# Turned strips, eight 32-column adds on VectorE, and column registers loaded together, in a GNN kernel

**Profile.** The page is one execution under the profiler, slowest core; times in us unless marked ns, Lnnn a source line. Parts: engine busy times, 40 slices in busy tenths (PEclk is TensorE's granted clock), DMA queues, the critical chain, the costliest instruction groups (busy, mean ns, idle before and its releaser), DMA issues.

```text
span 3664.1 us, 45867 instructions
## 1 busy us (share of the span) xinstructions
PE 2595.0 (71%) x15812; PEld 1880.8 (51%) x15812; DVE 1426.5 (39%) x3544; ACT 944.7 (26%) x1512; POOL 2024.6 (55%) x2155
## 2 busy tenths in 40 slices
PE   2555655655655557895988887688898767888886
PEld 1333343333433335774666665466666545666664
DVE  5655655655565565660122222112121220313133
ACT  0010110101101113552433333233343323333331
POOL 5556656565565561015666665466666545565654
PEclk6777776767777778997999998889899978999998
DMA  3333334343343334984777777567676955767684
GB/s 110 103 109 113 128 123 130 111 130 123 107 132 115 110 113 146 321 301 154 240 248 233 256 249 253 185 205 245 223 260 216 311 165 181 238 219 225 218 264 129
DMA packets 361540, 681.85 MB, mean 186 GB/s; under 512 B 44244, under 2 KB 190634, under 8 KB 355404
## 3 DMA queue, kind: packets, MB, share of 16 engines
q0 software_dynamic: 103152, 296.88, 26.1%
q10 hardware_dynamic: 154688, 222.02, 18.2%
q1 hardware_dynamic: 103451, 159.81, 12.6%
HBM read 560.99 MB, written 117.51 MB: 185 GB/s over the span
## 4 chain that ended last, share of the span: by engine, by line
PE 43%; another core or an unknown queue 21%; issue 13%; DVE 11%; ACT 5%; DMA 4%; DVEq 2%; ACTq 1%; SPq 0%; POOL 0%; POOLq 0%
PE ps L1058 20%; PE ps L922 7%; PE ps L960 6%; PE ps L970 3%; PE ps L904 3%; DVE vreg L1239 2%; DMA xs<-in_x_dram 2%; DMA hbuf<-parts_d 2%; ACT wide L779 2%; ACT strips L666 2%; PE ps L934 1%; DVEq L1232 1%; PE ps L1042 1%; DVE acc L1199 1%
## 5 line engine op out<-in xcount | busy, mean ns | idle before, releaser
L619 POOL DMA_INDIRECT ring<-table_d,idx x1248 | 1191.6, 955 | 828.3 <-issue 338.9
L1058 PE MATMUL ps<-wide,hbuf 128*128 128x512 f32 x4116 | 1116.1, 424 | 110.9 <-issue 51.1
L619 POOL DMA_INDIRECT ring<-in_x_dram,idx x832 | 817.3, 982 | 575.6 <-PE ps L911 243.6
L1058 PEld LDWEIGHTS ps<-wide,hbuf 128*128 128x128 f32 x4116 | 808.5, 204 | 364.2 <-issue 129.7
L779 ACT CAST wide<-abuf 128x1024 fp32r<-128x1024 uint8 (+1 forms) x588 | 551.7, 940 | 825.9 <-PE ps L1058 386.4
L922 PE MATMUL ps<-place,strips 128*128 128x128 f32 x2080 | 387.8, 345 | 495.9 <-ACT strips L666 195.8
L922 PEld LDWEIGHTS ps<-place,strips 128*128 128x128 f32 x2080 | 340.8, 246 | 573.4 <-ACT strips L666 240.2
L1199 DVE TENSOR_TENSOR acc<-acc,ps 128x256 f32 x260 | 107.7, 414 | 945.2 <-PE ps L922 695.1
L934 PE MATMUL ps<-vreg 128*128 128x300 bf16 x832 | 213.9, 373 | 320.7 <-DVE vreg L1239 232.2
L666 ACT COPY strips<-ps 128x512 f32<-128x512 f32 x260 | 151.2, 581 | 1102.7 <-remote 831.0
L1239 DVE TENSOR_TENSOR vreg<-vreg,ps 128x600 f32 x416 | 327.2, 787 | 214.5 <-remote 139.9
(11 more groups left out here) (131 smaller groups left out, 1544.7 us busy)
## 6 DMA issues: line engine op xcount, KB each, us to landing
hbuf<-parts_d ACTq DMA_DIRECT2D x84, 1024.0 KB
hbuf<-parts_d ACTq DMA_DIRECT2D x84, 768.0 KB
abuf<-ad_d ACTq DMA_DIRECT2D x63, 896.0 KB
parts_d<-vreg SPq DMA_DIRECT2D x72, 512.0 KB, 6.2
h_d<-ureg SPq DMA_DIRECT2D x23, 1024.0 KB
ureg<-h_d POOLq DMA_DIRECT2D x23, 1024.0 KB, 8.3
ad_d<-vreg SPq DMA_DIRECT2D x28, 784.0 KB
ring<-table_d,idx POOLq DMA_INDIRECT x1248
```

What stands on the lines that cost most here:

```text
L619: pool.indirect_dma_start(out=ring[:, i % SLOTS, j, :], out_offset=None, in_=table[0:N, :], in_offset=at).then_inc(g["rows"][i % SLOTS], 16)
L1058: ins = pe.matmul(ps[:, 2 + 4 * q + h, 0:(n1 - 4 * q) * P].rearrange("p (s n) -> p s n", n=P), hbuf[:, bl, e * D + h * P:e * D + (h + 1) * P],
```

**Timings so far.**

| | before |
|---|---|
| time, median of 3 runs | 3647.17 us (3645.06 to 3649.16) |
| the profiled execution: its own time | 3665.95 us |
| its span in the trace | 3664.1 us |
| mean granted TensorE clock | 0.835 |
| busy share PE / DVE / ACT / POOL | 71% / 39% / 26% / 55% |
| PE busy, 90 to 1350 us (aggregation 0) | 717.99 us of 1260 |
| PE busy, 2350 to 3000 us (aggregation 2 and ends of its neighbours) | 537.50 us of 650 |
| DVE busy, the same two stretches | 726.96 us and 147.62 us |
| POOL busy, the same two stretches | 740.48 us and 381.87 us |

**Task.**

```python
def _L0_gnn_ref(x, edge_index, W1, b1, gamma, beta, W2, b2):
    agg = segment_sum(x[src], dst)
    h1 = (agg + x) @ W1 + b1
    h1 = relu((h1 - mean(h1)) * rsqrt(var(h1) + BN_EPS) * gamma + beta)
    return relu(h1 @ W2 + b2)
def layer(h, W, b):                      # inside _L1_gnn_ref, with loops and degree norm
    h = h @ W.T
    agg = segment_sum(h[src] * norm[:, None], dst)
    return relu(agg + b)
x = _layernorm(x + _L0_gnn_ref(x, ...))
x = _layernorm(x + layer(layer(layer(x, W1, b1), W2, b2), W3, b3))
```

**Modification.** In aggregations 1 to 3 the sums with `place` are replaced by four transposes of `strips` (`turn_strips`), and VectorE adds each tile's 32 columns to `acc` by an add of its own, each waiting for the one before (`add_strips`). The pattern `place` is no longer made there. The columns of the tiles are computed once, early in aggregation 0, on TensorE (`sparse_rows`) and VectorE (`tile_starts`). All columns are now read into registers by `columns`, several at a time where several are used, with no test of their bounds at run time; the bounds are applied where the rows are made. Aggregation 0, "the border with statistics aggregated ahead", keeps `group_sums`.

```diff
@@ -71,6 +71,7 @@
     assert all(g1 < NG for g0, g1 in DENSE) and 4 < NSG[0] and MSG <= 8
     SPARSE = [k for k in range(NG) if not any(g0 <= k < g1 for g0, g1 in DENSE)]
     NSP = len(SPARSE)
+    GATHERED = [(e0, e1) for e0, e1 in zip([0] + [g1 for _, g1 in DENSE], [g0 for g0, _ in DENSE] + [NG]) if e0 < e1]
     EVERY = list(range(NG))
     DLOADS = NB // BLOCKS
 
@@ -188,6 +189,7 @@
         lot = sb("lot", [P, G0[ND], TILES])
         keyt = sb("keyt", [P, G0[ND], TILES])
         ctl = sb("ctl", [1, NG], I32)
+        tilec = sb("tilec", [1, NSP * TILES], I32)
         offs = sb("offs", [1, NT], I32)
         bases = sb("bases", [1, NS], I32)
         early = sb("early", [1, 1], I32)
@@ -200,6 +202,7 @@
 
         acc = sb("acc", [P, DH, NCOL])
         ring = sb("ring", [P, SLOTS, TILES, D])
+
 
         hot = sb("hot", [P, 2, TILES, NARROW])
         place = sb("place", [P, 2, HALVES, WIN])
@@ -913,6 +916,25 @@
                                             start=True, stop=True, tile_position=(0, j * NARROW))
                 ins.then_inc(g["strip"], 1)
 
+            def sparse_rows():
+
+                pe.wait_ge(s_kt, 2)
+                at = 0
+                for g0, g1 in GATHERED:
+                    for j in range(TILES):
+                        ins = pe.matmul(ps[0:1, 0, at:at + g1 - g0], gcol[:, 2 + j:3 + j], ident[0:NG, g0:g1],
+                                        start=True, stop=True)
+                        at += g1 - g0
+                ins.then_inc(s_kt, 1)
+
+            def turn_strips(a, i):
+                g = aggs[a]
+                pe.wait_ge(g["kept"], i + 1)
+                wait(pe, g["acc"], i * TILES)
+                for at in range(0, HALVES * D, P):
+                    ins = pe.transpose(ps[:, 5, at:at + P], strips[:, i % 2, at:at + P], ident[:, :])
+                ins.then_inc(g["sum"], 1)
+
             def group_sums(a, i):
                 g = aggs[a]
                 pe.wait_ge(g["kept"], i + 1)
@@ -921,10 +943,9 @@
                     for u in range(HALVES):
                         ins = pe.matmul(ps[:, 5, h * WIN:(h + 1) * WIN], strips[:, i % 2, u * D + h * P:u * D + (h + 1) * P],
                                         place[:, i % 2, u, :], start=(u == 0), stop=(u == HALVES - 1))
-                if a == 0:
-                    for u in range(HALVES):
-                        ins = pe.matmul(ps[0:1, 5, DH * WIN:DH * WIN + WIN], counts[:, i % 2, u:u + 1],
-                                        placeb[:, i % 2, u, :], start=(u == 0), stop=(u == HALVES - 1))
+                for u in range(HALVES):
+                    ins = pe.matmul(ps[0:1, 5, DH * WIN:DH * WIN + WIN], counts[:, i % 2, u:u + 1],
+                                    placeb[:, i % 2, u, :], start=(u == 0), stop=(u == HALVES - 1))
                 ins.then_inc(g["sum"], 1)
 
             def build(t):
@@ -1022,6 +1043,8 @@
                     tile_keys()
                 if k == 2:
                     flag = regular(pe)
+                if k == 1:
+                    sparse_rows()
                 for t in LATE_AT[k]:
                     build(t)
                 for c in AT0[k]:
@@ -1081,7 +1104,7 @@
                     group_strips(a, i)
                     for step in STEPS_AT[a][i][:n]:
                         dense_step(*step)
-                    group_sums(a, i)
+                    turn_strips(a, i)
                     for step in STEPS_AT[a][i][n:]:
                         dense_step(*step)
                     for n, c in enumerate(cs):
@@ -1141,7 +1164,7 @@
             dve.tensor_copy(shift[:, :, :].rearrange("p g u -> p u g"),
                             ps[:, 6, 0:HALVES * P].rearrange("p (u g) -> p u g", g=P)[:, :, 0:NG]).then_inc(s_idx, 1)
             dve.wait_ge(s_ptr, 8)
-            dve.tensor_copy(ctl[:, :], ps[0:1, 7, 0:NG])
+            dve.tensor_scalar(ctl[:, :], ps[0:1, 7, 0:NG], 0.0, float(N - 1), ALU.max, ALU.min)
             dve.tensor_copy(rowt[:, 0:2 * P].rearrange("p (i g) -> p i g", i=2)[:, :, 0:NG],
                             ps[0:1, 7, 0:2 * P].rearrange("p (i g) -> p i g", i=2)[:, :, 0:NG]).then_inc(s_idx, 1)
 
@@ -1170,7 +1193,7 @@
                 off, wide, less, past = (vreg[0:1, n * NT:(n + 1) * NT] for n in range(4))
                 span, under, over = (vreg[0:1, 4 * NT + n * NG:4 * NT + (n + 1) * NG] for n in range(3))
                 for g, (t0, t1) in enumerate(zip(FIRST, LAST)):
-                    dve.tensor_copy(bases[:, g:g + 1], lows[:, t0:t0 + 1])
+                    dve.tensor_scalar(bases[:, g:g + 1], lows[:, t0:t0 + 1], 0.0, float(N - 1), ALU.max, ALU.min)
                     dve.tensor_tensor(off[:, t0:t1 + 1], lows[:, t0:t1 + 1],
                                       lows[:, t0:t0 + 1].to_broadcast([1, t1 + 1 - t0]), ALU.subtract)
                 dve.tensor_tensor(wide, tops, lows, ALU.subtract)
@@ -1187,6 +1210,18 @@
                 step(dve.tensor_reduce(worst[:, 2 * LIMITS:2 * LIMITS + 1], worst[:, LIMITS:2 * LIMITS], AX_X, ALU.max))
                 step(dve.tensor_scalar(early[:, :], worst[:, 2 * LIMITS:2 * LIMITS + 1], 0.5, None, ALU.is_lt))
 
+            def tile_starts():
+
+                dve.wait_ge(s_kt, 3)
+                at = 0
+                for g0, g1 in GATHERED:
+                    n, i = (g1 - g0) * TILES, SPARSE.index(g0) * TILES
+                    dve.tensor_scalar(tilec[:, i:i + n].rearrange("p (g j) -> p j g", j=TILES),
+                                      ps[0:1, 0, at:at + n].rearrange("p (j g) -> p j g", g=g1 - g0),
+                                      0.0, float(NCOL - NARROW), ALU.max, ALU.min)
+                    at += n
+                dve.drain()
+
             def one_hot(out, at):
                 return dve.tensor_tensor(out, at.unsqueeze(2).to_broadcast([P, TILES, WIN]),
                                          iota[:, :].unsqueeze(1).to_broadcast([P, TILES, WIN]), ALU.is_equal)
@@ -1198,20 +1233,41 @@
                 to = acc[:, :, bass.ds(start, WIN)]
                 return dve.tensor_tensor(to, to, bank[:, 0:DH * WIN].rearrange("p (h n) -> p h n", h=DH), ALU.add)
 
+            def columns(row, at, n, most):
+
+                _, starts = nc.values_load_multi_w_load_instructions(
+                    row[0:1, at:at + n], [mybir.EngineType.DVE], min_val=0, max_val=most,
+                    skip_runtime_bounds_check_because="the row is cut to these bounds where it is made")
+                return starts
+
             def make_hot(a, i, k):
                 g = aggs[a]
                 wait(dve, g["sum"], i - 1)
-                dve.tensor_tensor(hot[:, i % 2, :, :], rel[:, k, :].unsqueeze(2).to_broadcast([P, TILES, NARROW]),
-                                  iota[:, 0:NARROW].unsqueeze(1).to_broadcast([P, TILES, NARROW]), ALU.is_equal)
+                ins = dve.tensor_tensor(hot[:, i % 2, :, :], rel[:, k, :].unsqueeze(2).to_broadcast([P, TILES, NARROW]),
+                                        iota[:, 0:NARROW].unsqueeze(1).to_broadcast([P, TILES, NARROW]), ALU.is_equal)
+                if a > 0:
+                    ins.then_inc(g["hot"], 1)
+                    return
                 dve.tensor_tensor(place[:, i % 2, :, :], shift[:, k, :].unsqueeze(2).to_broadcast([P, HALVES, WIN]),
                                   iota[:, :].unsqueeze(1).to_broadcast([P, HALVES, WIN]), ALU.is_equal).then_inc(g["hot"], 1)
 
             def add_group(a, i, k):
                 g = aggs[a]
-                start = dve.value_load(ctl[0:1, k:k + 1], min_val=0, max_val=N - 1)
+                start, = columns(ctl, k, 1, N - 1)
                 wait(dve, g["acc"], i)
                 dve.wait_ge(g["sum"], i + 1)
                 add(a, start, ps[:, 5, :]).then_inc(g["acc"], 1)
+
+            def add_strips(a, i):
+
+                g = aggs[a]
+                starts = columns(tilec, i * TILES, TILES, NCOL - NARROW)
+                dve.wait_ge(g["sum"], i + 1)
+                turned = ps[:, 5, :].rearrange("p (u h j n) -> p u h j n", u=HALVES, h=DH, j=STRIPS)
+                for j, start in enumerate(starts):
+                    wait(dve, g["acc"], i * TILES + j)
+                    to = acc[:, :, bass.ds(start, NARROW)]
+                    dve.tensor_tensor(to, to, turned[:, j // STRIPS, :, j % STRIPS, :], ALU.add).then_inc(g["acc"], 1)
 
             def tile_hot(t):
                 at, j = t // TILES, t % TILES
@@ -1229,7 +1285,7 @@
             def add_tile(t):
                 if t in FIRST:
                     clear_block(FIRST.index(t))
-                off = dve.value_load(offs[0:1, t:t + 1], min_val=0, max_val=P - SPAN)
+                off, = columns(offs, t, 1, P - SPAN)
                 dve.wait_ge(s_bm, t + 1)
                 wait(dve, s_ba, t)
                 if t == 0:
@@ -1395,6 +1451,8 @@
                     step(dve.drain())
                     tile_keys(step)
                     tile_rows(step)
+                if k == 1:
```

(14 more changed lines are left out.)

**Forecast.** The prediction took TensorE to set the pace in aggregations 1 to 3. 3647 - 112 (transposes) + 50 (adds ahead of layers) gave 3585 us, put at 3590 because TensorE's idle time absorbs some gain; range 3515 to 3665.

**After the run.** New time over old: 1.0053, so slower.

| | before | after |
|---|---|---|
| median of 18 runs each | 3656.74 us | 3676.36 us |
| lowest and highest | 3645.06 and 3674.71 | 3663.77 and 3694.26 |
| ratio to before, 95% interval | | 1.0053 [1.0036, 1.0070] |
| profiled execution: its span | 3664.1 us | 3658.6 us |
| aggregations 1 to 3 in it | 2024.3 us | 2043.0 us |

The kernel became 0.53% slower. The two profiled executions as wholes stand the other way round, because aggregation 0 differs between single executions (its first table row left at 1450.1 us before and at 1429.8 after, and between 1411.9 and 1438.5 in the experiments). So the stretches are compared: aggregations 1 to 3 are counted from the first gather from a table to the end.

The account below looks back on a forecast made before the run.

Parts of the forecast that it names:

- TensorE sets the pace: Aggregations 1 to 3: TensorE, busy over four fifths, sets the time; transposes save 0.72 us a group, 112 us over 156 groups.
- Eight adds take 3.3 us in place of 0.42: VectorE's chained adds: hidden where no chunk is finished, else ahead of the layer, losing 0.7 us on average, 50 us in all.
- the slack of 1.96 us that one turn showed: Chunk ready at 2522.95, layer begun at 2524.91; other turns were said to have more dense steps between.
- The new column reads are worth about 5 us: Aggregation 0: reads lie mostly under running adds; dropping bounds tests gives perhaps 5 us, setup of tile columns costs about that.
- The strongest way to a slower end: Eight addresses hold VectorE's sequencer; 73 layers start 2.5 us later, 180 us lost against 112: 3715 us; slower overall 0.18.

**Why the prediction was wrong.**

The main cause: in the turns of aggregations 1 to 3 that finish a chunk, VectorE's eight column reads and eight chained adds stand between the transposes and the chunk's layer and delay it, and that costs more than the transposes save. With the whole change but one read and one add of 128 columns in every turn (the adds of seven tiles left out) the kernel took 0.9889 of the time before; with eight reads and adds only in the turns without a chunk 0.9848; with eight only in the turns with one 1.0041; with all of them, as changed, 1.0053. With eight reads but one add it took 0.9933, so the adds are the greater part. TensorE's idle time right ahead of the layers went from 28.3 us to 84.6.

The forecast was 3647 - 112 + 50, near 3590 us; the medians were 3656.74 before and 3676.36 after. Step by step:

**TensorE sets the pace, so its saving of 0.72 us a group comes off the end (112 us). This step failed.** The work saved is near: from 1.35 us a group to 117.3 us over 155 groups, 0.76 us, so 0.59 a group and 92 us in all. But with the transposes and a single add the time was only 0.5% below that of the kernel with the new column reads alone, 17 us. The other two kernels with transposes and a single add ahead of each layer lay at 0.9933 and 0.9848, which is 1 and 32 us below it; so the 17 is uncertain, but far below 92. Two things ate the rest. First, TensorE's other matmuls became slower: the dense ones, which nothing touched, took 431 ns in place of 424, at a granted clock of 0.88 to 0.90 in place of 0.89 to 0.91, and TensorE's busy time in aggregations 1 to 3 fell by 51 us only. (In the kernel as changed they took 429 ns, 14 us in all, at 0.87 to 0.89.) Second, 38 of these 51 us came back as idle time. The turns without a chunk hardly react to TensorE's time in the sums: they took 11.9 us with the sums, 12.0 with transposes and one add, 12.0 with the sums made twice. TensorE is idle for 2.5 us in such a turn of the kernel before, 1.3 of them ahead of the sums, for ScalarE's copy of the strips. So the busy share was read as pace: TensorE was busy for four fifths, and its idle fifth was taken to be slack that stays as it is. The check from the other side agrees: the sums made twice, nominally 210 us more, cost 69 us, as the clock rose to 0.93 to 0.95 and the waits ahead of the sums shrank.

The Trainium skill ("TensorE: Matmul & The Clock Gate", the part on the HAM clock gate) says that activity is what releases the throttle. These runs agree: the granted clock was 0.93 to 0.95 with more TensorE work, 0.89 to 0.91 before, 0.87 to 0.90 with less.

**Eight adds take 3.3 us in place of 0.42 and lose 0.7 us in each of some 73 turns (50 us). This step held in place and in sum, by two misses that cancel.** The adds took 222 ns each (0.23 was forecast) and started 0.35 us apart, not 0.43, so eight take 2.7 us and not 3.3: from the first add to `us` it is 2.9 us, where it was 0.62. And the slack of 1.96 us that one turn showed was not typical: many turns had more, but in 18 of 75 the layer began less than 0.4 us after `us` already before, and in 39 after. Those 18 are the last six layers of each aggregation, with no dense matmuls between transposes and layer; there each layer waits 2.4 us longer on average, and they have 43 of the 56 us by which TensorE's waits ahead of the layers grew. That 0.7 us was near as an average (56 us over 75 turns are 0.75) was luck, as it had been taken for all turns alike. Eight reads and adds everywhere against one: 1.0053 / 0.9889 is 1.7%, 60 us, nearly all of it in the turns with a chunk; with eight reads in both it is 1.2%, 44 us. A turn with a chunk took 13.09 us, against 12.33 with one read and add.

The Trainium skill ("VectorE: DVE Perf Modes", the section on the TRN2 errata) gives the fp32 `tensor_tensor` add as (N+151)/0.96 ns. The trace agrees: an estimate by that formula is 224 ns for 64 elements, measured 222, and 424 for 256, measured 422. Eight adds of 64 elements take 1.8 us, one of 256 takes 0.42: splitting one add into eight costs four times its time, without the waits between.

**The new column reads are worth about 5 us, given back by the setup. This term was too small.** With the reads alone the kernel took 0.9936 [0.9902, 0.9970] of the time before, 23 us less. The forecast took it that they lie mostly under running adds. What the setup of the tile columns costs was not measured by itself. Which read gains, and whether by time on VectorE's queue or by something else that fewer instructions bring (44,275 in the trace in place of 45,867), was not isolated.

So, by the ratios, the reads gave 23 us, the transposes with one add 17, and the eight reads and adds took 60: 20 us slower, where 112 - 50 had been forecast as a gain. (The three parts are quotients of one chain of ratios, so that they add up to the measured 20 us confirms nothing.) The strongest way to a slower end had been named as addresses that hold VectorE's sequencer up beyond 5 us a block and lose 2.5 us in each turn with a chunk. That is not what happened: the adds ran every 0.35 us, the block took 2.7 us, and a loss of that size shows in 18 turns only; the kernel is slower because the gain on the other side is not there.

What sets the 11.9 us of a turn without a chunk remains open. GpSimd's gathers are eight starts 1.25 us apart, 10 us, and they too wait for strips; no run changed them. Nor was it separated whether the clock fell because TensorE had less work or because transposes took the place of matmuls.

**What to carry to other kernels.**

An engine that is busy for 80% of a stretch need not set its pace: look whether its idle time falls behind the same hand-over in every turn, and count as saved only what stands in the way of that hand-over. Test it cheaply by doubling the work in question before removing it: here 210 us of extra matmuls cost 69. Work may go to an engine with much idle time only where it doesn't stand in the chain of a turn; small chained instructions pay their fixed part and a semaphore each time, here 2.3 us more ahead of each layer. And the slack ahead of a waiting step is to be read in all its turns, the last ones of a stage above all: here 18 of 75 had none.

**What the hardware showed that was not expected.**

- TensorE's granted clock moved with its load: 0.87 to 0.90 with transposes, 0.89 to 0.91 with the sums made once, 0.93 to 0.95 with the sums made twice, so that untouched matmuls of 128x512 took 429 to 431, 424 and 411 ns.
- A chain of small adds, each waiting on a semaphore for the one before, ran at one per 0.35 us, 0.13 us beyond the 0.22 of the add; ahead of the add of 128x512 that makes `us` the same kind of wait left 0.20 us, behind an add of 128x64 as behind one of 128x256.
- Column reads without bounds tests, with no other part of the change, shortened the kernel by 0.64%.
